# Six squares of four tiles by seven half-width products in the last sweep of a four-layer graph kernel

**Profiler page.** The page is one execution under the profiler, slowest core; times in us unless marked ns, Lnnn a source line. Parts: engine busy times, 40 slices in busy tenths (PEclk is TensorE's granted clock), DMA queues, the critical chain, the costliest instruction groups (busy, mean ns, idle before and its releaser), DMA issues.

```text
span 1229.1 us, 8800 instructions
## 1 busy us (share of the span) xinstructions
PE 1173.7 (95%) x3077; PEld 549.3 (45%) x3077; DVE 749.0 (61%) x831; ACT 627.2 (51%) x483; POOL 100.6 (8%) x77
## 2 busy tenths in 40 slices
PE   1879999998999999999999999999999999999998
PEld 1434544444444444444445444444444444444444
DVE  6899981125866666667655777787466767731113
ACT  2222210003968888778758677988238486710000
POOL 2132200011400000000010000000111000000000
PEclk8889999998999999999999999999999999999999
DMA  9999987974697796578798454555765665658871
GB/s 360 420 420 421 420 349 261 372 273 170 228 407 293 288 358 272 208 276 330 282 386 347 153 184 158 171 210 198 287 256 214 267 231 202 223 207 309 304 273 34
DMA packets 52288, 338.69 MB, mean 276 GB/s; under 512 B 5749, under 2 KB 10774, under 8 KB 12054
## 3 DMA queue, kind: packets, MB, share of 16 engines
q1 hardware_dynamic: 42336, 303.06, 65.3%
q10 hardware_dynamic: 9910, 35.08, 7.1%
HBM read 305.60 MB, written 32.52 MB: 275 GB/s over the span
## 4 chain that ended last, share of the span: by engine, by line
PE 85%; DVE 6%; ACT 3%; DMA 3%; issue 2%; POOL 0%; SPq 0%; DVEq 0%; ACTq 0%
PE main L1310 52%; PE chain L1310 29%; DMA tiles<-in_adj_dram 2%; PE small L1325 2%; DVE weights L1243 1%; DVE recips L1245 1%; ACT recips L965 1%; DVE recips L1065 1%; DVE weights L1250 1%; DMA weights<-in_adj_dram 1%; PE small L1352 1%; ACT recips L966 1%; PE main L1360 1%; ACT operand_a L916 0%; PE small L1344 0%
## 5 line engine op out<-in xcount | busy, mean ns | idle before, releaser
L1310 PE MATMUL main<-tiles,operand_b 128*128 128x512 f32 x792 | 350.4, 596 | 1.6 <-ACT operand_b L886 1.6
L1310 PE MATMUL chain<-tiles,operand_b 128*128 128x512 f32 x640 | 289.4, 599 | 2.0 <-ACT operand_b L886 2.0
L1310 PEld LDWEIGHTS main<-tiles,operand_b 128*128 128x128 f32 x792 | 149.5, 192 | 180.4 <-issue 179.9
L1310 PE MATMUL main<-tiles,operand_a 128*128 128x512 f32 x512 | 227.3, 596 | 0.6 <-ACT operand_a L909 0.6
L1243 DVE TENSOR_TENSOR weights<-tiles,recips 128x2048 f32<-128x2048 f32 x64 | 147.1, 2298 | 90.7 <-ACT recips L966 74.0
L1250 DVE SCALAR_TENSOR_TENSOR weights<-tiles,recips 128x2048 f32<-128x2048 f32 x64 | 148.1, 2314 | 73.8 <-ACT recips L975 73.8
L1310 PEld LDWEIGHTS chain<-tiles,operand_b 128*128 128x128 f32 x640 | 122.5, 192 | 153.8 <-issue 152.0
L974 ACT ACTIVATE recips<-recips,radial 128x2048 f32<-128x2048 f32 x64 | 127.9, 1999 | 81.2 <-DVE recips L1245 75.8
L1310 PEld LDWEIGHTS main<-tiles,operand_a 128*128 128x128 f32 x512 | 97.1, 192 | 118.4 <-issue 118.4
L1245 DVE SCALAR_TENSOR_TENSOR recips<-weights,recips 128x2048 f32<-128x2048 f32 x64 | 146.7, 2292 | 2.2
L965 ACT ACTIVATE recips<-tiles,tiny 128x2048 f32<-128x2048 f32 x64 | 127.6, 1993 | 34.3 <-DVE weights L1250 33.4
(11 more groups left out here) (127 smaller groups left out, 606.3 us busy)
## 6 DMA issues: line engine op xcount, KB each, us to landing
tiles<-in_adj_dram SPq DMA_DIRECT2D x238, 1024.0 KB, 6.7
kept_weights<-weights ACTq DMA_DIRECT2D x29, 1024.0 KB, 7.3
weights<-kept_weights SPq DMA_DIRECT2D x29, 1024.0 KB, 4.8
weights<-in_adj_dram SPq DMA_DIRECT2D x17, 1024.0 KB, 12.6
x<-in_x_dram SPq DMA_DIRECT2D x4, 512.0 KB, 14.5
tiles<-in_adj_dram SPq DMA_DIRECT2D x4, 512.0 KB, 19.9
weights<-degrees ACTq DMA_DIRECT2D x1, 2048.0 KB, 10.1
out_dram<-scratch ACTq DMA_DIRECT2D x7, 256.0 KB, 3.6
```

The lines of the kernel that those rows point to most:

```text
L1310: last = nc.tensor.matmul(bank[:, :], operand_of[s.layer][:, B * s.j + b, :], moving[:, b, :], start=s.first and b == 0, stop=s.last and b ...
```

**Timings so far.**

| | before |
|---|---|
| median of 3 runs | 1231.91 us |
| the profiled execution | 1230.79 us |
| its span in the profile | 1229.1 us |
| TensorE matmul busy | 1173.7 us (95%) |
| VectorE busy | 749.0 us (61%) |
| ScalarE busy | 627.2 us (51%) |
| HBM read | 305.60 MB |
| chain that ended last | PE 85%, DVE 6%, ACT 3%, DMA 3% |

**Task.**

```python
def _L3_gnn_ref(node_features, adj_matrix, weight, bias):
    a_hat = adj_matrix + jnp.eye(n)
    d_hat = jnp.sum(a_hat, axis=1)
    d_inv_sqrt = jnp.where(d_hat > 0, jax.lax.rsqrt(d_hat), 0.0)
    adj_normalized = d_inv_sqrt[:, None] * a_hat * d_inv_sqrt[None, :]
    support = node_features @ weight
    return adj_normalized @ support + bias
...
h = jnp.maximum(_layernorm(x), 0.0)
x = x + _L3_gnn_ref(h, adj, L3_gnn_weight, L3_gnn_bias)
```

**Modification.** Six squares of 2 x 2 tiles, (0,0), (0,1), (0,2), (0,3), (1,2) and (1,3) in units of two panels, are multiplied by a scheme with seven products in place of eight, where a product takes 64 features of the operand (the eight are four tiles times two halves of the features). Two such half-width products form a "pair": one writes partitions 0 to 63 of a bank, the other 64 to 127. A square has three pairs of its own and half of a fourth, shared with the next square. VectorE forms the sums of tiles in place (four a square), the sums and differences of the halves of the operand, and puts the parts together. The other 14 products stay as they are, spread between the squares. Product (1, 0) moves from the sweep before into this one; the bias is added to x in the sweep before, after each row's norm; and the three weight slots become tile slots in the last sweep.

```diff
-ONES_AHEAD = 2
+ONES_AHEAD = 3
...
-LAST_BUT_ONE = (NP - 1, NP - 2)
+IN_THE_LAST_SWEEP = ((NP - 1, NP - 2), (1, 0))
+SQUARES = ((0, 0), (0, 1), (0, 2), (0, 3), (1, 2), (1, 3))
+PLAIN = [(2, 2), (2, 3), (3, 3), (4, 5), (4, 4), (4, 6), (4, 7), (5, 6), (5, 5), (5, 7), (6, 6), (6, 7), (7, 6), (7, 7)]
...
-    l3 = [(i, j, True, False) for i in up for j in range(i, NP)]
-    l3[-1:-1] = [(*LAST_BUT_ONE, True, False)]
+    l3 = [(i, j, True, False) for i, j in PLAIN]
...
+        def first(n):
...
+            q.k = {1: pair(1, q.first, q.last, [("top", "d", q, "-a2-b2"), ("bottom", "a", q, "b1-b2")],
+                           [q.tiles["a"], q.tiles["d"]], 0, q)}
+            form(q, "a", "c")
+            form(q, "c", "d")
+            if n + 2 < len(squares):
+                half_forms(squares[n + 2].j)
...
+        def third_form(n):
+            form(squares[n], "d", "a")
...
+        def second(n):
+            q = squares[n]
+            q.k[2] = pair(2, q.first, q.last, [("top", "c", q, "a2-a1"), ("bottom", "b", q, "a1+b1")],
+                          [q.tiles["c"], q.tiles["b"]], q.forms["c"], q)
+            form(q, "b", "d")
...
+        def third(n):
+            q = squares[n]
+            q.k[3] = pair(3, q.first, q.last, [("top", "d", q, "a1+b2"), ("bottom", "a", q, "b2")],
+                          [q.tiles["d"], q.tiles["a"]], q.forms["d"], q)
+            if n + 1 < len(squares):
+                third_form(n + 1)
...
+        def fourth(n):
+            q, other = squares[n], squares[n - 1]
+            q.k[4] = pair(4, other.first, q.last, [("top", "b", other, "a1"), ("bottom", "b", q, "a1")],
+                          [other.tiles["b"], q.tiles["b"]], max(other.forms["b"], q.forms["b"]), q)
...
+        half_forms(0)
+        plain(*next(turn))
+        half_forms(1)
+        plain(*next(turn))
+        plain(*next(turn))
+        first(0)
+        third_form(0)
+        open_sum = None
+        for n in range(len(squares)):
+            if n + 1 < len(squares):
+                first(n + 1)
+            if open_sum is not None:
+                combine(open_sum, 5)
+                open_sum = None
+            if n % 2 == 0 and n and fourth(n - 1):
+                open_sum = squares[n - 1]
+            plain(*next(turn))
+            second(n)
+            third(n)
+        plain(*next(turn))
+        fourth(n)
...
+                elif s.kind == "half_forms":
...
+                    nc.vector.scalar_tensor_tensor(out=half_form(s.j, "-a2-b2"), in0=a2, scalar=-1.0, in1=b2,
+                                                   op0=ALU.mult, op1=ALU.subtract)
+                    nc.vector.tensor_tensor(half_form(s.j, "b1-b2"), b1, b2, ALU.subtract)
+                    nc.vector.tensor_tensor(half_form(s.j, "a2-a1"), a2, a1, ALU.subtract)
+                    nc.vector.tensor_tensor(half_form(s.j, "a1+b1"), a1, b1, ALU.add)
+                    nc.vector.tensor_tensor(half_form(s.j, "a1+b2"), a1, b2, ALU.add).then_inc(half_forms_made, 1)
+                elif s.kind == "tile_form":
+                    dve.wait_ge(products_done, s.after + 1)
+                    for visit in s.tiles:
+                        wait_loaded(dve, visit)
...
+                    nc.vector.tensor_tensor(tile_of(s.to), tile_of(s.to), tile_of(s.of), ALU.add).then_inc(tiles_formed, 1)
...
+                elif s.kind == "pair":
+                    pe.wait_ge(half_forms_made, s.halves)
...
+                    bank = banks[s.bank]
+                    for b in range(B):
+                        for half, tile, q, name in s.parts:
+                            last = nc.tensor.matmul(bank[TOP if half == "top" else BOTTOM, :], half_form(q.j, name)[:, b, :],
+                                                    tile_of(q.tiles[tile])[:, b, :],
+                                                    start=s.first and b == 0, stop=s.last and b == B - 1)
+                    last.then_inc(products_done, 1)
```

More of the change, by code:

```diff
@@ L123, in sweeps @@
     l1b = [(NP - 1 - i, NP - 1 - j, True, j < i) for i, j in turn]
-    l2 = [(i, j, True, j < i and (i, j) != LAST_BUT_ONE) for i, j in turn]
-    l3 = [(i, j, True, False) for i in up for j in range(i, NP)]
-    l3[-1:-1] = [(*LAST_BUT_ONE, True, False)]
+    l2 = [(i, j, True, j < i and (i, j) not in IN_THE_LAST_SWEEP) for i, j in turn]
+    l3 = [(i, j, True, False) for i, j in PLAIN]
     return [(None, L0, rows), (L0, None, l0), (L1A, L1B, l1a), (L1B, L2, l1b), (L2, L3, l2), (L3, None, l3)]
@@ L158, in __init__ @@
         self.tick = 0
-        self.count = dict.fromkeys(["product", "main", "chain", "spill", "small", "norm", "first_norms", "result", "biased"], 0)
+        self.count = dict.fromkeys(["product", "main", "chain", "spill", "small", "norm", "first_norms", "result", "biased", "form", "combined"], 0)
         self.readers = {"ev": [], "rows": [], "ht": []}
@@ L193, in stage @@
             s.e_first = e_first
[L194 removed]
+            s.y = panel.y if panel.ev is None else None
+            if panel.ev is not None:
+                self.readers["ev"][panel.ev] = s.e
             made_by = ("small", s.e)
@@ L389, in product @@
             self.emit("layer0_evacuate", i=i, bank=g.bank, k=k, chain_count=self.made["partial", layer, i])
+        elif layer == L3 and i in (2, 3):
+            self.emit("early_evacuate", i=i, bank=g.bank, k=k, chain_count=self.made["partial", layer, i])
+            self.added[i] = n + 1
         else:
@@ L394, in product, with last_sweep, visit, plain @@
             self.begin(layer, i, self.tick, ready=("main", n), **ev)
+    def last_sweep(self):
+        self.last_visits = len(self.visits)
+        mains = sorted([("main", b) for b in range(MAIN_BANKS)], key=lambda b: self.bank_used.get(b, 0))
+        self.square_banks = [mains[1], ("chain", 0), ("chain", 1), mains[2]]
+        self.plain_bank = {2: mains[0], 3: mains[2], 4: mains[0], 5: mains[0], 6: mains[0], 7: mains[1]}
+        squares = []
+        for n, (i, j) in enumerate(SQUARES):
+            q = Step("square", i=i, j=j)
+            q.first = n == 0 or SQUARES[n - 1][0] != i
+            q.last = n == len(SQUARES) - 1 or SQUARES[n + 1][0] != i
+            q.order = sorted({s[0] for s in SQUARES}).index(i)
+            q.forms = {}
+            squares.append(q)
+        halves = {}
+        def visit(i, j):
+            self.visits.append(Step("visit", i=i, j=j))
+            return len(self.visits) - 1
+        def plain(i, j):
+            self.product(visit(i, j), L3, i, j, "main")
+            self.run_due()
+        def half_forms(j):
+            if j not in halves:
+                self.need(L3, 2 * j)
+                self.need(L3, 2 * j + 1)
+                halves[j] = len(halves)
+                s = self.emit("half_forms", j=j)
+                s.operands = [self.made_by[L3, 2 * j], self.made_by[L3, 2 * j + 1]]
+                s.k = self.last_l2
+        def form(q, to, of):
+            f = self.count["form"]
+            self.count["form"] += 1
+            s = self.emit("tile_form", i=q.i, j=q.j)
+            s.f, s.to, s.of = f, q.tiles[to], q.tiles[of]
+            s.tiles = [s.to, s.of]
+            s.after = q.k[2] if to == "b" else q.k[1]
+            s.formed = max(q.forms.get(to, 0), q.forms.get(of, 0))
+            s.ones = q.ones if q.i == q.j else 0
+            s.square = q
+            q.forms[to] = f + 1
+        def pair(part, first, last, parts, tiles, forms, q):
+            bank = self.square_banks[part - 1]
+            s = self.emit("pair", i=q.i, j=q.j, k=self.count["product"], bank=bank, first=first, last=last,
+                          bank_free=self.bank_user.get(bank, ("main", 0)))
+            s.part, s.parts, s.tiles, s.forms = part, parts, tiles, forms
+            s.halves = max(halves[x.j] for x in (p[2] for p in parts)) + 1
+            s.operands = [self.made_by[L3, 2 * x.j + h] for x in (p[2] for p in parts) for h in (0, 1)]
+            s.square = q
+            self.count["product"] += 1
+            self.tick += 1
+            if last:
+                self.bank_user[bank] = (f"square {part}", q.order + 1)
+                self.bank_used[bank] = s.k + 1
+            return s.k
+        def combine(q, part):
+            i = q.i
+            if part == 1:
+                q.y = [2 * q.order, 2 * q.order + 1]
+            s = self.emit("combine", i=i, k=q.k.get(part))
+            s.part, s.order, s.y = part, q.order, q.y
+            s.partials = [self.made.get(("partial", L3, 2 * i + h), 0) for h in (0, 1)]
+            s.added = max(self.added.get(2 * i + h, 0) for h in (0, 1))
+            if part in (3, 5):
+                h = part // 4
+                self.count["combined"] += 1
+                p = self.begin(L3, 2 * i + h, self.tick + 2, ready=("combined", self.count["combined"]), ev=None)
+                p.y = q.y[h]
+        def first(n):
+            q = squares[n]
+            half_forms(q.j)
```

(209 more changed lines are left out.)

18 lines of the change are left out of this document (14 added, 4 removed).

**Forecast.** TensorE was taken as the bound. 10.3 us saved, less 3.4 for lone records, 2.6 for lost overlap and 2 for waits, left 2.3 us: 1229.5 us, range 1222 to 1247.

**After the run.** Run time stayed within half a per cent, down by 0.47%.

The changed kernel takes 1225.09 us, median of 5 runs (1223.29 to 1225.40), against 1230.74 us for the kernel before beside it. The ratio is 0.9953 with a 95% interval of 0.9939 to 0.9968: faster by 0.47% (0.32 to 0.61%), 5.65 us by the medians. The profiled execution took 1225.40 us, its span 1223.6 us against 1229.1 us. One execution of the kernel before, at 3241.09 us, was disturbed: the ratio leaves it out, and without it that kernel's median is 1230.19 us.

What follows compares the result with a forecast made beforehand.

Steps and rivals of the forecast that it cites:

- The prediction's first term: In the squares of the last sweep, 21 pairs replace 24 products at 3.43 us each: 10.3 us leaves the path.
- That the two halves run beside each other: In TensorE's array, both halves of a pair were assumed to run together, so a pair costs 3.43 us like a product.
- The rival that the halves run one after the other: In the squares, a pair costs 6.86 us, 61.7 us more in all, giving 1294 us; slower by over 2%: chance 0.12.
- The term that failed: In each of about eight runs of pairs, the first and last record stand alone: 3.4 us given back.
- The price of the width: At both ends of about eight runs of pairs, the overlap of records counts as lost: 2.6 us given back.
- The waits: VectorE, idle in the last stretches but working in order, gets sums and recombination; 2 us of waits were added.
- Transfers: In the squares, tile transfers rise to about 340 GB/s against 307 at a share of 0.87: tight, priced at zero.
- Weight loads: Milder rival: loads show between halves, 0.1 to 0.19 us for each of 84 steps, adding 8 to 16 us; no separate chance.

**Why the prediction was right, and where its sum was off.**

The forecast was 1229.5 us, 2.3 us (0.19%) faster than the kernel before, in a range of 1222 to 1247; measured were 1225.09 us, faster by 5.65 us (0.32 to 0.61%). The direction and the range held, and so did the mechanism that the forecast rests on; the gain was more than twice what the sum gave.

**The main cause.** TensorE bounds the last sweep, and the change has it do the work of 24 products with 21 pairs of half-width products at the same price each: 3.43 us, 10.3 us saved. With the three saved pairs put back and all else kept the kernel took 1235.70 us, 0.34% slower than the kernel before (0.23 to 0.45%), so the saving is the whole of the gain, and the rest of the change costs 4.55 us (2.8 to 5.5 by the interval). The traces place 4.13 us of it, 3.15 + 0.88 + 0.10 as told below; the other 0.4 us is inside that interval. The prediction's first term, 3 x 3.43 us, is right.

**That the two halves run beside each other** was assumed, and is what the saving rests on. It holds: the matmul records of the upper and lower half start 0.01 us apart at a step of 0.43 us, and two pairs inside a run take 6.87 us. The rival that the halves run one after the other (1294 us) fell by the result alone. Issuing the four multiplications of one half ahead of the other's showed what a lone half costs: 1.77 to 2.10 us more in each of nine runs of pairs, 17 us in all (1242.26 us, one execution). The Trainium skill, "TensorEngine Tiling (Array Packing)", section "Key Properties", says that tiles run matmuls and weight loads independently; the trace agrees, with loads of the two halves 0.01 us apart.

**The term that failed** is "in each the first and last record stand alone, 8 x 0.43 = 3.4 us": at each end of a run of pairs a half was to run without its partner. The prediction had no row for it. The first two records of the first run of pairs start at 1099.17 and 1099.18 us and its last two at 1105.66 and 1105.67: the term is zero. With it struck, the forecast's sum would have been 5.7 us. That this is so near 5.65 us is partly luck: the terms left were 2.6 us for the width and 2 us for waits, where 3.15 us and 0.98 us were found, most of the latter in a place that the prediction did not look at.

**The price of the width**, the overlap of records lost at both ends of eight runs, was put at 16 x 0.16 = 2.6 us. Measured are nine runs of pairs, that is nine rows of pairs without full-width work between them, 0.15 us into one and 0.20 us out: 3.15 us. Issuing six of the full-width products between the squares as two halves took those steps away one by one (3.63 to 3.43 us, 7.02 to 6.87 us) and the kernel took 1223.76 us. The same section of the Trainium skill says that a change of tiling mode drains the array; 0.15 and 0.20 us are what the change costs here, and between the two widths no weights are loaded for 0.76 us into the first run and 0.81 us out of it, where 0.24 to 0.29 us pass between two loads of one width.

**The waits** were put at 2 us, in the last sweep. There it is 0.10 us: VectorE's 24 in-place sums (2.29 us each) and its other new work take it to 19.18 of 20 us in the busiest stretch, but it keeps up with TensorE but for that wait. The margin is small: with the six products as halves the same wait was 0.45 us. 0.88 us were lost where the prediction did not look, in the sweep of layer 2: the addition of the bias, which the change moved there, delays VectorE's work, at the longer of two waits the mask of a diagonal tile. With the addition put back to its old place those waits were gone, and 0.85 us stood in the chain at the end instead (1225.18 us).

**Transfers** were priced at zero, and that held: the forecast 340 GB/s became up to 360 at a share of 0.89, with no wait of TensorE; with the six products as halves one wait for a tile, 0.06 us, appeared. **Weight loads**, named as a danger of 8 to 16 us, take 137 ns for a half-width matrix and do not show inside a run: those of the two halves overlap each other and the step of 0.43 us.

**What to carry to other kernels.**

Where TensorE is the bound and another engine has room, fewer multiplications by a seven-for-eight scheme can pay, provided that a half-width product is put beside its partner, record by record, and that half-width and full-width work are not mixed more often than needed: here each visit to half width cost 0.35 us, and queueing the partners four multiplications apart cost 1.77 to 2.10 us more a visit, which was more than the whole saving. Take the gain from the steps between records in a stretch, not from a theory of the queue. When a small operation is moved off one engine's busy stretch, look at what it is put in front of: 0.68 us of bias addition cost 0.88 us ahead of a diagonal mask and 0.85 us at the end.

**What the runs showed of the hardware that was not expected.**

With the two halves of a pair queued one behind the other, TensorE did not work them off in program order. After four lone records of the upper half (1098.99 to 1100.76 us) it started the lower half's first record beside the fifth, ahead of three of the upper half that were queued before it, and kept that offset of four records through the run of pairs. The loss was therefore 1.77 us for a run of one pair and 2.10 us for one of four, and not a multiple of the pairs. How far ahead it can look in other orders was not tried.

A half-width float32 matrix loads in 137 ns where a full one takes 190, while the matmul record of a half-width product is as long as that of a full one (592 to 599 ns against 592 to 598 in the changed kernel): width alone buys nothing, only the second half beside it does.
